# Second-layer attention stage: keys of four sequences computed earlier, full and tiled matrix work grouped, one exponential for four heads

**Profiler page.** One profiled execution on the slowest core, in us unless ns is written; L12 is line 12 of the kernel. 1 busy time (PEld: TensorE's weight loads), 2 busy tenths in 40 slices (PEclk: granted clock), 3 DMA queues, 4 the chain that ended last, 5 costly groups with the idle time before them and its releaser, 6 DMA issues.

```text
span 480.4 us, 12230 instructions
## 1 busy us (share of the span) xinstructions
PE 396.1 (82%) x3946; PEld 292.9 (61%) x3946; DVE 315.9 (66%) x1118; ACT 283.0 (59%) x920; POOL 190.8 (40%) x342
## 2 busy tenths in 40 slices
PE   1867666569799979768699789989999999978995
PEld 0433323247567745557599788856777767646875
DVE  3699999975389856563344466257878777754842
ACT  1599999984655624323378667456656667564330
POOL 1645445440044416571654374023655442332200
PEclk9988999968999979856799999999999999995999
DMA  6998996001000000001233333100000000000011
GB/s 115 151 297 243 291 288 146 1 0 24 15 6 5 5 2 25 26 31 56 89 114 108 94 101 95 34 23 13 24 12 23 14 3 2 2 2 0 4 41 45
DMA packets 60512, 30.88 MB, mean 64 GB/s; under 512 B 16034, under 2 KB 58020, under 8 KB 60452
## 3 DMA queue, kind: packets, MB, share of 16 engines
q1 hardware_dynamic: 55668, 24.85, 20.0%
q0 software_dynamic: 2048, 4.20, 3.1%
q10 hardware_dynamic: 2736, 1.07, 1.1%
HBM read 14.37 MB, written 15.73 MB: 63 GB/s over the span
## 4 chain that ended last, share of the span: by engine, by line
PE 37%; issue 5%; DVE 5%; DMA 2%; ACT 2%; SPq 1%; POOL 1%; another core or an unknown queue 1%; POOLq 0%; DVEq 0%; ACTq 0%
PE psum L1809 8%; PE psum L1842 5%; PE psum L1820 4%; PE psum L1592 4%; PE psum L1860 3%; PE psum L1874 2%; PE psum L1853 2%; PE psum L1856 1%; PE psum L1898 1%; SPq L578 1%; PE psum L1879 1%; PE psum L1916 1%; ACT work L827 1%; PE psum L1900 1%; PE psum L1903 1%
## 5 line engine op out<-in xcount | busy, mean ns | idle before, releaser
L714 ACT ACTIVATE wa<-psum,negmax 128x120 f32<-128x120 f32 x256 | 68.4, 445 | 1.7 <-DVE negmax L1111 1.6
L1809 PE MATMUL psum<-c_area,work 128*128 128x128 f32 x368 | 52.5, 289 | 0.0
L1809 PEld LDWEIGHTS psum<-c_area,work 128*128 128x128 f32 x368 | 47.8, 203 | 0.1
L1627 PE MATMUL psum<-wa 64*128 64x480 f32 x128 | 38.3, 682 | 11.4 <-issue 8.3
L827 ACT ACTIVATE work<-work,d 128x32 f32<-128x32 f32 (+2 forms) x128 | 42.7, 335 | 6.6 <-DVE d L1512 6.5
L1124 DVE BATCH_NORM_STATS2 scored<-wa 128x6 f32<-128x240 f32 x128 | 43.3, 399 | 4.4 <-issue 4.2
L746 ACT ACTIVATE work<-psum 120x1024 f32<-120x1024 f32 x32 | 31.0, 1022 | 24.1 <-PE psum L1750 24.1
L1458 DVE TENSOR_TENSOR c_area<-psum,c_area 128x256 f32<-128x256 f32 x46 | 19.5, 423 | 38.3 <-ACT c_area L802 26.6
L909 POOL TENSOR_TENSOR wa<-kT,cst 128x960 f32<-128x960 f32 x16 | 28.6, 1791 | 37.5 <-ACT kT L695 37.5
L980 POOL DMA_INDIRECT by_expert<-scored,rows_at x32 | 31.6, 988 | 25.8 <-PE psum L1592 18.2
L1029 POOL DMA_INDIRECT c_area<-by_expert,rows_at x32 | 31.5, 984 | 25.5 <-DMA by_expert<-c_area 17.9
(11 more groups left out here) (263 smaller groups left out, 982.9 us busy)
## 6 DMA issues: line engine op xcount, KB each, us to landing
by_expert<-work SPq DMA_DIRECT2D x12, 768.0 KB, 6.6
c_area<-by_expert SPq DMA_DIRECT2D x46, 64.0 KB
by_expert<-c_area SPq DMA_DIRECT2D x46, 64.0 KB
x<-in_x_dram ACTq DMA_DIRECT2D x16, 64.0 KB, 3.8
work<-in_L_ffn_w_down_dram SPq DMA_DIRECT2D x1, 1024.0 KB
wa<-mscratch SPq DMA_DIRECT2D x64, 2.0 KB
out_dram<-wa SPq DMA_DIRECT2D x32, 32.0 KB, 1.6
wa<-in_ctx_dram SPq DMA_DIRECT2D x16, 60.0 KB, 4.4
```

What stands on the lines that cost most here:

```text
L714: e = nc.scalar.activation(prob[:, z, head, :], psum[:, score_bank(b, half) + h // 4, (h % 4) * LK:(h % 4 + 1) * LK], ACT.Exp, bias=negmax ...
L1627: m = nc.tensor.matmul(psum[:, score_bank(b, half) + g, 0:4 * LK], qs[rows, z, :], kexp[rows, z, 4 * half:4 * half + 4].rearrange("p i k - ...
L1809: m = nc.tensor.matmul(psum[:, n % 2, j * P:(j + 1) * P], ct_w[:, n % 2, j * P:(j + 1) * P], ct_xT[:, n % 2, :], start=True, stop=True)
```

**Old kernel.**

| what | value |
| --- | --- |
| three timed runs | 480.28, 486.35, 479.3 us; median 480.28 |
| the profiled execution: its own time, its span | 482.2 us, 480.4 us |
| mean granted TensorE clock | 0.928 of full |
| PE, DVE, ACT, POOL busy over the span | 396.1, 315.9, 283.0, 190.8 us |
| stage d: first key matmul, last scores matmul of the steady part | 307.26 us, 425.64 us |

**Reference program.**

```python
x = x + _L0_xattn_ref(_layernorm(x), ctx, ctx, ...)
x = x + _L0_ffn_ref(_layernorm(x), ...)            # 8 experts, top 2
x = x + _L1_xattn_ref(_layernorm(x), ctx, ctx, ...)  # the stage of this change
x = x + _L1_ffn_ref(_layernorm(x), ...)            # 8 experts, top 2

def _L1_xattn_ref(query, key, value, Wq, bq, Wk, bk, Wv, bv, Wc, bc):
    HEADS, DH, K = (8, 128, 64)
    DILATIONS = np.array([1, 1, 2, 2, 4, 4, 8, 8])
    q = einsum('bld,hed->bhle', query, Wq) + bq
    k = einsum('bld,hed->bhle', key, Wk) + bk
    v = einsum('bld,hed->bhle', value, Wv) + bv
    idx = arange(Lq)[None, :, None] + (arange(K) - (K - 1) // 2) * DILATIONS[:, None, None]
    valid = (idx >= 0) & (idx < Lq)
    k_win, v_win = gather(k, clip(idx)), gather(v, clip(idx))
    scores = where(valid, einsum('bhld,bhlkd->bhlk', q, k_win), -1e9)
    out = einsum('bhlk,bhlkd->bhld', softmax(scores), v_win)
    return out_of_heads @ Wc.T + bc
```

**Change tried.** The key matmuls of the first two pairs of sequences (four sequences) move to steps 18 to 21 of stage b's pipeline, ahead of the expert tiles, and ScalarE adds their bias; the first expert tile waits for them. In stage d the key bias of the later pairs is shared, two heads of each half on VectorE and two on ScalarE. TensorE's work in a step is put in another order: first everything that uses all rows and columns, then everything that uses 32-column tiles (the 64-column tiles of heads 2 and 3 are cut into 32-column ones). Turning and output lag one step more, the values have a ring of three buffers. For heads 4 to 7 VectorE subtracts the maximum and sums the exponentials, and ScalarE does one exponential over the 128 columns instead of four with accumulation. The residual bias moves from VectorE to GpSimd.

```diff
+RING_V = 3
...
-        vw = area(0, 2048).rearrange("p (z c) -> p z c", z=2)
+        vw = area(0, 1024 * RING_V).rearrange("p (z c) -> p z c", z=RING_V)
...
         def turned_at(ph, b):
+            if ph == "d":
+                return keep[:, LQ:2 * LQ]
             return psum[:, BANK_KEEP if ph == "c" and part_of(b) else BANK_TAIL, 0:LQ]
...
-        TURN_C, TAIL_D, LOGITS_D = 2, 3, 4
+        EARLY_PAIRS = 2
+        EARLY_KEYS = {NB + 2 + i: divmod(i, 2) for i in range(2 * EARLY_PAIRS)}
+        TURN_C, TURN_D, NORM_D, TAIL_D, LOGITS_D = 2, 2, 3, 4, 5
...
+            def early_keys(step):
+                if step in EARLY_KEYS:
+                    p, half = EARLY_KEYS[step]
+                    act.wait_ge(d_kps, 2 * p + half + 1)
+                    for i in range(4):
+                        h = 4 * half + i
+                        k = nc.scalar.activation(keys[:, p, h].rearrange("p b s -> p (b s)"),
+                                                 psum[:, 2 * half + i // 2, 2 * P * (i % 2):2 * P * (i % 2 + 1)],
+                                                 ACT.Identity, bias=uvec[:, h:h + 1])
+                    k.then_inc(d_keys_act, 1)
...
+                                    (7, lambda b, z: b_halves(b + 7)), (7, lambda b, z: early_keys(b + 7))], peel=NB)
...
                 act.wait_ge(d_vwp, b + 1)
-                reused(act, d_y, b)
-                nc.scalar.copy(vw[:, z], psum[:, 4:6, :].rearrange("p a c -> p (a c)")).then_inc(d_vw, 1)
+                if b >= RING_V:
+                    act.wait_ge(d_y, b - RING_V + 1)
+                nc.scalar.copy(vw[:, (b + 1) % RING_V], psum[:, 4:6, :].rearrange("p a c -> p (a c)")).then_inc(d_vw, 1)
 
             def d_softmax(b, z):
                 act.wait_ge(d_max, b + 1)
                 reused(act, d_a, b)
-                for h in range(H1):
-                    e = nc.scalar.activation(of_head(e1, z, h), of_head(s1, z, h), ACT.Exp, bias=d8[:, z, 0, h:h + 1],
-                                             accum_out=d8[:, z, 1, h:h + 1])
-                e.then_inc(d_exp, 1)
+                for h in range(4):
+                    nc.scalar.activation(of_head(e1, z, h), of_head(s1, z, h), ACT.Exp, bias=d8[:, z, 0, h:h + 1],
+                                         accum_out=d8[:, z, 1, h:h + 1])
+                act.wait_ge(d_less, b + 1)
+                nc.scalar.activation(by_head(e1, z, 2), by_head(s1, z, 2), ACT.Exp).then_inc(d_exp, 1)
...
-            software_pipeline(act, [(0, d_vw_copy), (1, d_aT_copy), (TAIL_D, tail_evict("d")), (0, d_ctail), (0, d_softmax),
-                                    (7, lambda b, z: e_early(b + 7))], peel=NB)
+            def d_keys(p, half):
+                act.wait_ge(d_kps, 2 * p + half + 1)
+                act.wait_ge(d_s, 2 * p - 2)
+                for h in range(4 * half + 2, 4 * half + 4):
+                    k = nc.scalar.activation(keys[:, p % 2, h].rearrange("p b s -> p (b s)"), psum[:, 1, 2 * P * (h % 2):2 * P * (h % 2 + 1)],
+                                             ACT.Identity, bias=uvec[:, h:h + 1])
+                k.then_inc(d_keys_act, 1)
+
+            def d_next_keys(b, z):
+                if EARLY_PAIRS <= b // 2 + 1 < NB // 2:
+                    d_keys(b // 2 + 1, b % 2)
+
+            software_pipeline(act, [(1, d_vw_copy), (2, d_aT_copy), (TAIL_D, tail_evict("d")), (0, d_ctail), (1, d_softmax),
+                                    (0, d_next_keys), (7, lambda b, z: e_early(b + 7))], peel=NB)
...
+                    if h and at >= TURN_D + 1:
+                        pool.wait_ge(d_y, at - TURN_D)
...
+            def d_add_bias(b, z):
+                if b == 0:
+                    pool.wait_ge(l1_dve, L1_DONE)
+                pool.wait_ge(tails["c"]["xn"], b + 1)
+                nc.gpsimd.tensor_tensor(x[:, b, :], x[:, b, :], bias_rows[:, 0, :], ALU.add).then_inc(d_xb, 1)
...
-            software_pipeline(pool, [(0, lambda b, z: c_gather(b, 1)), (0, lambda b, z: c_tail(b, 1)),
-                                     (1, tail_rstd("d")), (TAIL_D, tail_keep("d")), (0, e_biases),
+            software_pipeline(pool, [(0, lambda b, z: c_gather(b, 1)), (NORM_D, tail_rstd("d")), (TAIL_D, tail_keep("d")),
+                                     (0, lambda b, z: c_tail(b, 1)), (0, d_add_bias), (0, e_biases),
...
+            def d_combine(step, z):
+                b = d_step(step, 0)
+                if b is not None:
+                    for stage in (c_combine, c_stats, c_aggr):
+                        stage(b, b % 2)
+
+            def d_cnorm(step, z):
+                b = d_step(step, 1)
+                if b is not None:
+                    c_norm(b, b % 2)
...
                 dve.wait_ge(d_kps, 2 * p + half + 1)
-                if p >= 2:
-                    dve.wait_ge(d_s, 2 * p - 2)
-                of = slice(4 * half, 4 * half + 4)
+                dve.wait_ge(d_s, 2 * p - 2)
+                of = slice(4 * half, 4 * half + 2)
                 nc.vector.tensor_tensor(keys[:, p % 2, of].rearrange("p h b s -> p h (b s)"),
-                                        psum[:, 0:2, :].rearrange("p a (h c) -> p (a h) c", h=2),
-                                        uvec[:, of].unsqueeze(2).to_broadcast([P, 4, 2 * P]), ALU.add).then_inc(d_keys_set, 1)
+                                        psum[:, 0, :].rearrange("p (h c) -> p h c", h=2),
+                                        uvec[:, of].unsqueeze(2).to_broadcast([P, 2, 2 * P]), ALU.add).then_inc(d_keys_dve, 1)
 
             def d_next_keys(b, z):
-                if b // 2 + 1 < NB // 2:
+                if EARLY_PAIRS <= b // 2 + 1 < NB // 2:
...
                 i.then_inc(d_max, 1)
+                dve.wait_ge(d_max, b + 1)
+                nc.vector.tensor_tensor(by_head(s1, z, 2), by_head(s1, z, 2),
+                                        d8[:, z, 0, 4:8].unsqueeze(2).to_broadcast([P, 4, 32]), ALU.add).then_inc(d_less, 1)
 
             def d_weights(b, z):
                 dve.wait_ge(d_exp, b + 1)
+                nc.vector.tensor_reduce(d8[:, z, 1, 4:8], by_head(e1, z, 2), AX_X, ALU.add).then_inc(d_sum4, 1)
+                dve.wait_ge(d_sum4, b + 1)
...
-            for half in range(2):
-                d_keys(0, half)
-            software_pipeline(dve, [(1, d_weights), (0, lambda b, z: e_route(b)), (0, d_scores), (2, tail_norm("d")),
-                                    (0, lambda b, z: c_tail(lambda late: d_step(b, late), 1)), (0, d_next_keys),
-                                    (0, add_bias(1, d_xb)), (1, d_residual), (1, tail_stats("d", d_x)), (1, tail_aggr("d")),
-                                    (7, lambda b, z: e_early(b + 7))], peel=NB)
+            software_pipeline(dve, [(0, lambda b, z: e_route(b)), (1, d_scores), (NORM_D, d_residual), (NORM_D, tail_stats("d", d_x)),
+                                    (NORM_D, tail_aggr("d")), (0, d_combine), (0, d_next_keys),
+                                    (0, d_cnorm), (1, d_weights), (NORM_D, tail_norm("d")), (7, lambda b, z: e_early(b + 7))], peel=NB)
...
+            def keys_of(p, half, bank):
+                for i in range(4):
+                    m = nc.tensor.matmul(psum[:, bank + i // 2, 2 * P * (i % 2):2 * P * (i % 2 + 1)], qk1[:, 4 * half + i, :],
+                                         ctxS[:, 2 * p:2 * p + 2, :].rearrange("p b s -> p (b s)"), start=True, stop=True)
+                m.then_inc(d_kps, 1)
+
+            def early_keys(step):
+                if step in EARLY_KEYS:
+                    p, half = EARLY_KEYS[step]
+                    pe.wait_ge(ld_late, 16 * (N_LATE + 1))
+                    if p:
+                        pe.wait_ge(d_keys_act, 2 * (p - 1) + half + 1)
+                    keys_of(p, half, 2 * half)
...
+                        pe.wait_ge(tails["c"]["ev"], min(NB, PART0.seqs + b + TAIL_D - 2 - TURN_C))
+                        if b == ROUTED + 1:
+                            pe.wait_ge(r_dve, 1)
...
+                if n == 0:
+                    pe.wait_ge(d_keys_act, 2 * EARLY_PAIRS)
...
             def d_keys(p, half):
-                if 2 * p + half:
-                    pe.wait_ge(d_keys_set, 2 * p + half)
-                for i in range(4):
-                    m = nc.tensor.matmul(psum[:, i // 2, 2 * P * (i % 2):2 * P * (i % 2 + 1)], qk1[:, 4 * half + i, :],
-                                         ctxS[:, 2 * p:2 * p + 2, :].rearrange("p b s -> p (b s)"), start=True, stop=True)
-                m.then_inc(d_kps, 1)
+                if 2 * p + half > 2 * EARLY_PAIRS:
+                    pe.wait_ge(d_keys_dve, 2 * (p - EARLY_PAIRS) + half)
+                    pe.wait_ge(d_keys_act, 2 * p + half)
+                keys_of(p, half, 0)
 
             def d_next_keys(b, z):
-                if b // 2 + 1 < NB // 2:
+                if EARLY_PAIRS <= b // 2 + 1 < NB // 2:
                     d_keys(b // 2 + 1, b % 2)
 
-            def d_values(b):
+            def d_values_whole(b, z):
```

(98 more changed lines are left out.)

**After the run.** Run time went down by 2.7%.

| what | before | after |
| --- | --- | --- |
| median | 481.51 us (10 runs) | 469.48 us (10 runs) |
| lowest, highest | 479.3, 487.34 us | 466.69, 476.56 us |
| ratio of the times | | 0.9727, 95% interval 0.9682 to 0.9772 |
| the profiled execution: time, span | 482.2, 480.4 us | 473.32, 471.5 us |
| mean granted TensorE clock | 0.928 | 0.915 |

The ratios and intervals in this document are of fast executions alone; two of the ten runs after, at 475.41 and 476.56 us, were slower ones at a granted clock of 0.901 and 0.897.

The account below looks back on a forecast made before the run. TensorE was taken to set the second attention's pace, losing time at tile-shape changes. 13 + 9 - 5 = 17 us saved there, less 4 us for early keys, net 13 us: 467 us, between 459 and 476.

Parts of the forecast that it names:

- The main cause: Second attention: TensorE loses some 0.15 us at each tile-shape change; seven fewer per step save about 1.1 us.
- The steady steps: Middle of the second attention: period falls from 7.46 to 6.5 us, about 13 us saved over 14 steps.
- 6.8 us had been allowed: Second attention, while the late gathers are combined: the new step period is perhaps 6.8 us instead of 6.5 us.
- The early keys: Ahead of the expert tiles: 32 passes cost 7 to 14 us, part hidden in TensorE's idle time; charged 4 us.
- The hoped-for higher clock of the first tiles: First expert tiles: they may find a higher TensorE clock after the early keys; no separate size given.
- The head of the stage: Start of the second attention: 7.3 us before first scores and near 3.5 us of key matmuls fall away; 9 us net.
- The charge of 2 us for late gathers: Start of the second attention: gathers of the last expert rows, needed early by VectorE, eat about 2 us of the saving.
- The extra step at the end: End of the second attention: the deeper pipeline adds a step with little in it, costing about 5 us.
- One exponential for four heads: Second attention softmax: VectorE gains a subtraction and a sum but gives up bias work; its step is nearly unchanged.
- The strongest way to the other side: VectorE limits steps at 7.4 us, early keys delay tiles 8 us, extra step costs 6 us: about 483 us; no separate chance.

**Why the prediction was right, and which of its terms were not.**

The prediction was 467 us, within 459 to 476 us, and the changed kernel took 469.48 us, 12 us less than before. The main cause was the one named: TensorE changed the shape of its tiles nine times in each step of the second attention and changes it twice now. With nine changes put back and all else kept, the kernel took 480.09 us instead of 467.34 us on the same chip, and its step went from 6.35 us back to the 7.46 us of the kernel before. Seven changes for 1.1 us is 0.16 us each, where 0.15 us had been read from the starts in the old timeline. With six changes the undisturbed step was 7.01 us, near the 6.99 us that four changes more than two make at this price. From nine changes to six, where the 64-column tiles are also cut into 32-column ones, the step fell by 0.45 us, 0.15 us a change; so the cutting costs next to nothing.

The Trainium skill, page "TensorEngine Tiling (Array Packing)", section "Key Properties", says that a change of the tiling mode, and not of the tile alone, drains TensorE. The traces agree: in the kernel before, idle time of 0.17 to 0.33 us of the weight loads stands at eight of a step's nine changes (0.12 us at the ninth), and in the kernel after none stands between the loads of one shape in the tiled part.

What the other parts were given in the sum, and what they measured:

- **The steady steps, forecast at 13 us, gave 10.4 us** (13 steps, 97.67 us before and 87.25 us after). The usual step, 6.35 to 6.43 us, was even shorter than the 6.5 us forecast, also while the late expert rows were combined, where 6.8 us had been allowed. But some were longer. While GpSimd built the bias tables of the last stage, VectorE's multiplication by the weights took 1.93 us instead of 1.09 us and two steps 7.2 us each; in the last steps, without keys to fill the time, TensorE waited over 2 us for the residual.
- **The early keys, charged with 4 us, cost 7.5 us.** So much longer it took from the last piece of work before them to the first expert tile than with the keys put back to their old place. The keys didn't slip into idle time, as the forecast had supposed of a part of them: their first eight passes ran at 3.44 us for what takes 1.9 us at full clock, the pieces between them still waited 1.7 us for ScalarE, and the first tile waits for ScalarE's last bias. The hoped-for higher clock of the first tiles came (0.88 against 0.76 from 220 to 240 us), but the next 20 us had a lower one (0.86 against 1.00), and the tiles took the same time to 0.3 us.
- **The head of the stage, forecast at 9 us saved, gave 6 us.** From its first matmul to the third sequence's scores it took 20.7 us before and 14.6 us after. The charge of 2 us for late gathers named the wrong wait: what held the second step was ScalarE's first copy of values, which TensorE waited 3.80 us for, and behind the wait it ran at half pace. Without early keys the total was 469.11 us against 467.34 us, and the third scores came at 327.58 and 327.52 us: cost and saving cancel.
- **The extra step at the end, charged with 5 us, cost nothing in sum.** From the last scores to the last turning it took 9.1 us instead of 7.8 us, but from there to the last matmul 36.7 us instead of 39.8 us. The work of the added step stands where TensorE had waited.
- **One exponential for four heads** was rightly taken as no gain by itself. With eight exponentials the kernel took 466.89 us, as fast as with one, because ScalarE had the time (busy 17.33 of 20 us in the steady part).

The last turning and the wait ahead of it, in the kernel before and in the kernel after:

```profile
433.48 1.11 PE L1592 MATMUL psum<-cst,work 128*128 128x128 f32 x4 [3.60 <-DVE work L1521]
...
428.20 0.66 PE L1640 MATMUL psum<-cst,work 128*128 128x128 f32 x4 [1.77 <-DVE work L1572]
```

Behind the longer wait the granted clock was 0.50 for 12 us (432 to 444 us); after the change it was 0.65 for 6 us (432 to 438 us) and 1.00 for the next 6 us. So part of the 3.1 us gained behind the last turning can be a shorter time at the lower clock, which the forecast did not count; no run separates it from the shorter waits.

These errors go both ways, some 3 us each too hopeful for keys, head and steady part and 7 us too cautious for the end. Together they make a gain of some 11 us where 13 us had been forecast; 12 us were measured. That the total came out 2.5 us above the forecast is therefore partly luck, and 1.2 us of it is only that later runs put the kernel before at 481.51 us and not at 480.28 us. The strongest way to the other side, VectorE as the limit at 7.4 us per step, came about in two steps only. In the usual step VectorE was busy 18.87 of 20 us, and taking 1.1 us from it changed nothing. In the two steps with the bias tables TensorE waited 0.7 to 0.8 us for it, and with eight exponentials, which take the subtraction and the sum from VectorE, these two fell from 7.2 us to 6.6 and 6.7 us.

With the early keys and the single exponential both undone the kernel still took 467.21 us, where the kernel before took 486.49 us. So the order of the matrix work, with the lags and rings that it needs and the moved bias work, carries the whole gain, as far as the spread of the runs (465.14 to 470.89 us) can tell. The lags, rings and bias work without the order carry little of it: that was the run at 480.09 us, against 483.33 us for the kernel before on its chip. What the order would give without the longer lag was not tried.

**What to carry to other kernels.**

Where TensorE is busy all through a step and the weight loads still show small stops, count how often consecutive matmuls differ in tile shape: here each change cost 0.16 us, and grouping the work of several pipeline stages by shape was worth 2.7% of the kernel, even with wide tiles cut to the narrow shape. Put the stages whose result another engine needs first into the group's early part: with the scores last in a step TensorE waited for VectorE, and the step took 7.33 us instead of 7.01 us. Work moved ahead "into idle time" is free only if nothing waits behind it; here 6.3 us saved later had been paid for with 7.5 us before.

**What the runs showed of the hardware that was not expected.**

VectorE and GpSimd slowed each other. Timeline of the kernel after, two steps:

```profile
358.42 1.09 DVE L1572 TENSOR_TENSOR work<-work,d 128x256 f32<-128x256 f32 x3
358.60 0.56 POOL L1087 TENSOR_TENSOR x<-x,small 128x128 f32<-128x128 f32 x1
...
377.80 1.93 DVE L1572 TENSOR_TENSOR work<-work,d 128x256 f32<-128x256 f32 x3
377.86 0.69 POOL L1087 TENSOR_TENSOR x<-x,small 128x128 f32<-128x128 f32 x1
...
378.51 1.08 POOL L1053 TENSOR_TENSOR b2t<-b2h,own 128x512 fp32r<-128x512 f32 x1
...
379.79 0.66 PE L1640 MATMUL psum<-cst,work 128*128 128x128 f32 x4 [0.82 <-DVE work L1572]
```

The three multiplications took 0.83 us in the kernel before, where only one-column additions and powers of GpSimd ran beside them. They take 1.09 us with GpSimd's bias addition, which the change moved there, and 1.93 us when a table of 1.08 us follows it; TensorE then waits 0.82 us. So the residual bias, 0.28 us taken from VectorE, came back as 0.26 us in these multiplications. The Trainium skill, page "SBUF — State Buffer", section "Terms", says that the two engines arbitrate for a shared pair of ports, held for a whole instruction, and that the loser blocks; the overlaps here agree with that, though no run took the addition away to test it.

ScalarE's first copy of the second attention, kernel after:

```profile
322.92 1.01 ACT L844 COPY work<-psum 128x1024 f32<-128x1024 f32 x1 [5.87 <-remote]
```

The values that it reads were complete at about 320.2 us, as the last of their tiles started with the group at 319.12 us and lasted 1.06 us, so it came 2.7 us late. The trace puts the wait down to another core or a queue that it doesn't name. The same wait, 5.87 to 5.89 us, stood in the changed kernel's second profile and with eight exponentials, and not at this place without early keys. With nine and with six changes of shape, both with early keys, the first copy had no such wait, but the second one had, of 3.38 and 4.09 us. What it was stays open; it is part of why the early keys gave back no more than they cost.
